# Eight batches through two attention blocks: batches as a pipeline across the batch boundary

### What is the reference?

```python
# x: (8, 1024, 256) f32
def attn(x, Wq, Wk, Wv, Wo):            # 16 query heads, 4 key/value heads, 64 wide
    q, k, v = heads(x @ Wq.T), heads(x @ Wk.T), heads(x @ Wv.T)
    q, k = apply_rope(q), apply_rope(k)
    scores = einsum('bhqd,bhkd->bhqk', q, repeat(k, 4)) / 8
    scores = where(causal_mask, -1e30, scores)
    threshold = top_k(scores, 64)[0][..., -1:]
    scores = where(scores < threshold, -1e30, scores)
    return merge(softmax(scores) @ repeat(v, 4)) @ Wo.T

def ffn(x, Wq, Wk, Wv, Wo, Wff):        # 16 heads, 16 wide
    q, k, v = split(x @ Wq), split(x @ Wk), split(x @ Wv)
    attn = softmax(einsum('bqd,bkd->bkq', q, k) / 16)
    z = l2_normalize(merge(einsum('bkq,bkv->bqv', attn, v)) @ Wo)
    z = l2_normalize(z @ Wff)
    return gelu(z)

x = x + attn(layernorm(x), ...)
x = x + ffn(layernorm(x), ...)
```

### Which lines change?

The loop body is turned: one turn of the loop now holds slots 6 to 17 of a batch (`AFT`), its second block, and slots 0 to 5 (`FORE`) of the next batch. Before the loop stand the first batch's start and its slots 0 to 5, behind it slots 6 to 17, the second block and the rest of the last batch.

- The next batch's norm is measured on VectorE in slot 11 and written in slot 12; it is transposed in slots 12 and 13. Its first k, q and v projections and ropes are made as group `HKV` in slots 13 to 16 (`early(j, again)`).
- The second block's output projection is made in slot 0 of the next batch, copied and squared by ScalarE in slot 1, L2-normed and transposed in slot 2, multiplied with Wff in slot 3, copied and squared in slot 4, and normed, put through Gelu and added in slot 5. `x_in` is copied to `acc` behind that, in GpSimd's slot 5.
- Buffers: the second block's `xnT` is now `probT`'s space (`xnT2`), `z` is `xn`, normed and put through Gelu in place, `znT` is half of `shared`; the squares go to a buffer of their own in bf16. Squares and Gelu of the second L2 norm read `z` in SBUF (before: the score banks); the store goes out from `xn`.
- The orders of the shared banks are kept by a class `Order`, for the part before the loop, one turn and the part behind it.

```diff
-def early(j):
+def early(j, again=True):
     g, h = divmod(j, GH)
     if h == 0 and GH <= j < HEADS:
         return [("q", g, 1, n) for n in range(2)]
-    if h == 0 or g + 1 >= HKV:
+    if h == 0 or j >= HEADS or g + 1 >= HKV + again:
         return []
...
+    return out + [("q", HKV, 1, n) for n in range(2)] if j == HEADS - 1 else out
+SPLIT = 6
+LAST_AT = 3
+NORM_AT = 12
+FORE, AFT = range(SPLIT), range(SPLIT, HEADS + 2)
...
         def _(pe):
...
+                if not t.aft:
+                    scores(0)
+                for j in js:
                     if 1 <= j <= HEADS:
                         flags(j - 1)
                     if j + 1 < HEADS:
                         scores(j + 1)
+                    if j == 0 and before:
+                        before_out()
                     if 1 <= j <= HEADS:
                         turn_probs(j - 1, 0)
                         turn_probs(j - 1, 1)
                     project_early(j)
+                    if j == LAST_AT and before:
+                        before_last()
...
+                    if j == NORM_AT and t.part != "end":
+                        turn_norm1(t)
+                    if j == LAST_AT - 1 and before:
+                        before_turned()
...
+            first = Turn("pre", 0, False)
+            turn_norm1(first)
+            heads(first, -1, "intro")
+            heads(first, 0, FORE)
+            with pe.Fori(0, B - 1) as b:
+                heads(Turn("loop", b, True), b, AFT)
+                second(Turn("loop", b, True), b)
+                heads(Turn("loop", b, False), b + 1, FORE)
+            final = Turn("end", B - 1, True)
+            heads(final, B - 1, AFT)
+            second(final, B - 1)
+            heads(Turn("end", B - 1, False), B, "out")
...
         def _(act):
...
+                        if j == NORM_AT and t.part != "end":
+                            deviation(t, "norm1")
+                        if j == 2 and before:
+                            before_norm(0)
+                        if j == LAST_AT + 2 and before:
+                            before_norm(1)
                         count(j, 0)
+                    if j == 1 and before:
+                        before_copied("out2", 0)
                     if j >= 2:
                         take_some(j - 2, range(2))
...
+                    if j == LAST_AT + 1 and before:
+                        before_copied("last", 2)
                     if j >= 2:
                         take_some(j - 2, range(2, ST))
+                    if j == LAST_AT and before:
+                        take_turned(znT, t, "last", znT_ready)
+                    if j == NORM_AT + 1 and t.part != "end":
+                        take_turned(xnT, t, "norm1", xnT_ready)
                     if j < HEADS:
                         count(j, 1)
...
+                    if j == LAST_AT + 2 and before:
+                        before_gelu()
                     if 1 <= j <= HEADS:
                         exponentials1(j - 1)
+                    if j == 1 and before:
+                        before_squares(0)
+                    if j == LAST_AT + 1 and before:
+                        before_squares(1)
...
         def _(dve):
...
+                    if j == 2 and before:
+                        before_inverse(0)
+                    if j == LAST_AT + 2 and before:
+                        before_inverse(1)
+                    if j == NORM_AT and t.part != "end":
+                        dve.wait_ge(stored, b * 16 + ONE)
+                        hold(dve)
+                        normalize(x_in, t, "norm1", (1,))
...
+                    if j == NORM_AT - 1 and t.part != "end":
+                        dve.wait_ge(x_loaded, b * 16 + 32)
+                        hold(dve)
+                        normalize(x_in, t, "norm1", (0,))
```

More of the change, by code:

```diff
@@ L92, in slot_scores @@
         out += [("scores", j + 1, i) for i in range(ST)]
-    out += early(j)
+    if j == 0 and before:
+        out += [("out2", n) for n in range(2)]
+    out += early(j, again)
+    if j == LAST_AT and before:
+        out += [("last", n) for n in range(2)]
     if j > GH and j % GH == 1:
@@ L109 @@
[L109 to L126, removed]
+def slot_turns(j, again=True, before=False):
+    out = []
+    if 1 <= j <= HEADS:
+        out += [("probs", j - 1, i, u) for i in range(ST) for u in range(TUSES[i])]
+    if j == NORM_AT and again:
+        out += [("norm1", u) for u in range(T_SEQ)]
+    if j == LAST_AT - 1 and before:
+        out += [("last", u) for u in range(T_SEQ)]
+    if j > GH and j % GH == 1:
+        out += [("o1", j // GH - 1, u) for u in range(OT)]
+    return out
@@ new lines, with over @@
+SPLIT = 6
+LAST_AT = 3
+NORM_AT = 12
+FIRSTS = [("scores", 0, i) for i in range(ST)]
+TAIL2 = [("out2", n) for n in range(2)] + [("last", n) for n in range(2)]
+MIDDLE = [("raw", u) for u in range(N_RAW)] + [("v2", n) for n in range(2)]
+INTRO = [("k", HKV, n) for n in range(2)] + [("q", HKV, qc, n) for qc in range(2) for n in range(2)]
+INTRO += [("v", HKV, n) for n in range(2)]
+def over(js, f, *more):
+    return [u for j in js for u in f(j, *more)]
+FORE, AFT = range(SPLIT), range(SPLIT, HEADS + 2)
@@ new lines, with __init__, place, before @@
+class Order:
+    def __init__(self, pre, aft, fore, end, weight=lambda use: 1):
+        loop = aft + fore
+        self.fore = set(fore)
+        self.lists = {"pre": pre, "loop": loop, "end": end}
+        self.at = {part: {u: k for k, u in enumerate(uses)} for part, uses in self.lists.items()}
+        self.weight = weight
+        self.n_pre, self.n_loop = len(pre), len(loop)
+        self.w_pre, self.w_loop = sum(map(weight, pre)), sum(map(weight, loop))
+        assert self.n_loop % 2 == 0
+    def place(self, t, use):
+        if t.part != "pre" and t.aft and use in self.fore:
+            return self.at["loop"][use] - self.n_loop
+        return self.at[t.part][use]
+    def before(self, t, use):
+        k = self.place(t, use)
+        return k if t.part == "pre" else self.n_pre + t.it * self.n_loop + k
+    def slot(self, t, use):
+        return (self.place(t, use) + (0 if t.part == "pre" else self.n_pre)) % 2
+    def in_slot(self, t, use):
+        k = self.place(t, use)
+        return k // 2 if t.part == "pre" else t.it * (self.n_loop // 2) + (self.n_pre + k) // 2
+    def done(self, t, use, more):
+        k = self.place(t, use) + more
+        if t.part == "pre":
+            return sum(map(self.weight, self.lists["pre"][:k])) if k >= 0 else k
+        base = self.w_pre + t.it * self.w_loop
+        if k >= 0:
+            return base + sum(map(self.weight, self.lists[t.part][:k]))
+        return base - sum(map(self.weight, self.lists["loop"][k:]))
@@ new lines @@
+@dataclass
+class Turn:
+    part: str
+    it: object
+    aft: bool
+S_ORDER = Order(INTRO + FIRSTS + over(FORE, slot_scores),
+                over(AFT, slot_scores) + MIDDLE,
+                FIRSTS + over(FORE, slot_scores, True, True),
+                over(AFT, slot_scores, False) + MIDDLE + TAIL2)
+NORM1, NORM2, LAST = [[(name, u) for u in range(T_SEQ)] for name in ("norm1", "norm2", "last")]
+T_ORDER = Order(NORM1 + over(FORE, slot_turns),
+                over(AFT, slot_turns) + NORM2,
+                over(FORE, slot_turns, True, True),
+                over(AFT, slot_turns, False) + NORM2 + LAST)
@@ L128, with ropes @@
+def ropes(js, again=True):
+    return [u for u in over(js, early, again) if u[0] != "v"]
+R_ORDER = Order([u for u in INTRO if u[0] != "v"] + ropes(FORE), ropes(AFT), ropes(FORE), ropes(AFT, False),
+                lambda use: 2 if use[0] == "k" else 1)
 RING2 = 3
@@ L320, in build, with s_use, s_slot, s_before @@
         block = ctx.enter_context(nc.Block())
[L323 to L343, removed]
+        def s_use(t, *use):
+            return S_ORDER.before(t, use)
+        def s_slot(t, *use):
+            return S_ORDER.slot(t, use)
+        def s_before(t, *use):
+            return S_ORDER.in_slot(t, use)
+        def t_use(t, *use):
+            return T_ORDER.before(t, use)
+        def t_slot(t, *use):
+            return T_ORDER.slot(t, use)
+        def t_before(t, *use):
+            return T_ORDER.in_slot(t, use)
+        def roped(t, use, more):
+            return R_ORDER.done(t, use, more)
+        def norm_no(t, name):
+            if t.part == "pre":
+                return 0
+            if t.part == "end":
+                return 1 + 2 * (B - 1)
+            return 1 + 2 * t.it + (1 if name == "norm2" else 0)
         def per_head(b, j):
@@ L533, in project_early @@
                 def project_early(j):
-                    for use in early(j):
+                    for use in early(j, t.part != "end"):
                         if use[0] == "k" and use[2] == 0:
@@ L563, in project_out, with before_out @@
                         last.then_inc(filled, 1)
[L566 to L571, removed]
+                def before_out():
```

(114 more changed lines are left out.)

462 lines of the change are left out of this document (243 added, 219 removed).

### What does the profiler show before the change?

How to read it: one execution, slowest core, us unless ns; L and a number is a source line. 1 busy time by engine, 2 the same in 40 slices (tenths; PEclk the granted TensorE clock), 3 DMA queues, 4 the chain that set the end, 5 groups by cost and what they waited for, 6 DMA issues and landing times. The chain is left out here.

```text
span 9721.5 us, 117814 instructions
## 1 busy us (share of the span) xinstructions
PE 6382.0 (66%) x30080; PEld 3898.8 (40%) x30080; DVE 7453.1 (77%) x17236; ACT 5431.5 (56%) x11120; POOL 4247.0 (44%) x2383
## 2 busy tenths in 40 slices
PE   5675756567567675666757757575675776756667
PEld 3454234352344523444235542353433444234442
DVE  6887768877588776888758877587875887768876
ACT  3555646456456564555645656464564565645656
POOL 4564046550456504555036650454513665045640
PEclk7777978779778797777877879777787787977778
DMA  0000100001000010000100001000010000100001
GB/s 25 5 6 2 70 18 5 5 2 70 18 5 6 2 70 18 5 5 2 70 18 5 6 2 70 18 6 5 2 70 18 6 6 2 70 18 5 6 15 61
DMA packets 99505, 198.41 MB, mean 20 GB/s; under 512 B 7552, under 2 KB 24320, under 8 KB 98560
## 3 DMA queue, kind: packets, MB, share of 16 engines
q1 hardware_dynamic: 98688, 189.50, 5.5%
HBM read 113.98 MB, written 75.50 MB: 19 GB/s over the span
## 5 line engine op out<-in xcount | busy, mean ns | idle before, releaser
L890 POOL TENSOR_SCALAR big<-big,limit 128x256 f32<-128x256 f32 (+6 forms) x896 | 2359.5, 2633 | 2135.4 <-DVE limit L1101 2135.4
L716 ACT ACTIVATE sign<-big,guess 128x256 bf16<-128x256 f32 (+6 forms) x2688 | 2185.3, 816 | 463.2 <-DVE guess L1048 268.3
L496 PE MATMUL banks<-kT,qT 128*128 128x512 f32 (+3 forms) x3072 | 1499.9, 620 | 901.2 <-DVE firsts L993 553.8
L529 PE MATMUL banks<-v,probT 128*128 128x64 f32 x9216 | 1369.1, 305 | 703.3 <-ACT probT L735 703.3
L529 PEld LDWEIGHTS banks<-v,probT 128*128 128x128 f32 x9216 | 1346.6, 227 | 772.4 <-ACT probT L735 528.4
L893 POOL TENSOR_TENSOR big<-big 128x256 f32<-128x256 f32 (+6 forms) x896 | 1445.7, 1613 | 74.8
L1297 DVE TENSOR_REDUCE nmax<-banks 128x1 f32<-128x1024 f32 x1024 | 1216.3, 1215 | 210.5 <-PE banks L626 203.0
L804 ACT ACTIVATE big<-banks,nmax 128x1024 f32<-128x1024 f32 x1024 | 1128.6, 1113 | 237.9 <-PE banks L639 189.1
L496 PEld LDWEIGHTS banks<-kT,qT 128*128 128x128 f32 x3072 | 616.2, 233 | 1516.3 <-DVE firsts L993 616.0
L735 ACT ACTIVATE probT<-banks 128x512 f32<-128x512 f32 (+3 forms) x1536 | 687.4, 486 | 899.2 <-PE banks L516 898.0
L752 ACT ACTIVATE spread<-mean_var 128x7 f32<-128x7 f32 x128 | 26.6, 208 | 1964.0 <-DVEq L1035 1964.0
(11 more groups left out here) (129 smaller groups left out, 7864.2 us busy)
## 6 DMA issues: line engine op xcount, KB each, us to landing
big<-q_stack SPq DMA_DIRECT2D x128, 256.0 KB
big<-k_stack SPq DMA_DIRECT2D x128, 256.0 KB
w<-in_w SPq DMA_DIRECT2D x32, 832.0 KB, 4.5
q_stack<-big SPq DMA_DIRECT2D x64, 256.0 KB, 2.5
k_stack<-big SPq DMA_DIRECT2D x64, 256.0 KB, 3.0
q_stack<-rope SPq DMA_DIRECT2D x64, 256.0 KB, 5.8
k_stack<-work SPq DMA_DIRECT2D x40, 256.0 KB, 7.2
x_in<-in_x SPq DMA_DIRECT2D x8, 1024.0 KB, 7.8
```

Source lines behind the costliest of these rows:

```text
L496: nc.tensor.matmul(score[s_slot(*use)][:, a:e], qT[:, h // 2, i * P:(i + 1) * P], kT[:, h % 2, a:e], start=True, stop=(e < n))
L529: last = nc.tensor.matmul(pv[j % 2][:, i * DH:(i + 1) * DH], probT[:, i % 2, m, :], v1[:, j // GH % 2, m, :], start=(m == 0), stop=(m == i))
L716: nc.scalar.activation(sign[:, n % 2, 0:(i + 1) * P], xs(j, i), ACT.Sign, bias=guess[:, j % 2, m, i:i + 1], accum_out=signs[:, j % 2, m, i ...
L890: nc.gpsimd.tensor_scalar(tile(rest, i), xs(j, i), limit[:, j % 2, i:i + 1], REMOVED, ALU.is_gt, ALU.mult).then_inc(over_ready, 1)
```

### What were the times without the change?

| what | before |
|---|---|
| median of three runs | 9783.87 us (9742.09 to 9823.52) |
| profiled execution, its own time | 9723.28 us |
| its span | 9721.5 us |
| mean granted TensorE clock | 0.79 |
| busy: PE, PE weight loads | 6382.0 us (66%), 3898.8 us (40%) |
| busy: VectorE (DVE) | 7453.1 us (77%) |
| busy: ScalarE (ACT) | 5431.5 us (56%) |
| busy: GpSimd (POOL) | 4247.0 us (44%) |

### What did the forecast say?

VectorE was taken to bound the slots and one serial chain the batch boundaries. 82 + 4 - 30 = 56 us, times 7 = 392 us; 9784 - 392 = 9392 us, called 9400 us with loop back edges; range 9290 to 9520 us.

### Did it help?

The kernel now needs 2.9% less time.

| what | before | after |
|---|---|---|
| median | 9803.69 us (9742.09 to 9850.88, 4 runs) | 9511.97 us (9461.39 to 9566.05, 4 runs) |
| ratio, 95% interval | | 0.9707 [0.9628, 0.9786] |
| profiled execution, span | 9723.28 us, 9721.5 us | 9461.39 us, 9459.3 us |
| mean granted clock | 0.79 | 0.795 |

What follows compares the result with a forecast made beforehand.

Steps and rivals of the forecast that it cites:

- the slots' limit (88% busy): Within the slots: VectorE bounds the kernel, busy 149.45 of 170 us, with TensorE at 71% and ScalarE at 59%.
- one chain of 82 us: Batch boundary: from second block's output projection to next batch's first scores, VectorE nearly idle; 82 us leave at 7 boundaries.
- 30 us a boundary: Slots: time added per boundary by the work moved into them, 30 us, set against the time removed.
- 17 for VectorE in full: Slots: VectorE's moved 17 us, counted in full because it has only 12% to spare there.
- 10 for half of ScalarE's 21: Slots: ScalarE's moved 21 us delays counts and exponentials that VectorE waits for; half counted, 10 us.
- 3 for TensorE's 51: Slots: TensorE's moved 51 us spreads over eight or so slots, each over a quarter idle; 3 us counted.
- nothing for GpSimd: Slots: GpSimd's 15 us from the boundary stretch, counted as adding nothing.
- the 4 us that it hoped for in slot 0: Old slot 0: loses the second query projection and the values ahead of head 1's scores, perhaps 4 us saved.
- The adverse case: Slots' chain: every moved piece lands on it, 89 us added for 86 removed, about 9805 us; chance of within 1%: 0.04.

### Why was the prediction right in direction, and which terms of its sum were short?

**The main cause, shown.** The kernel is faster because a serial chain of 82 us at each of seven batch boundaries, from the second block's output projection to the next batch's first scores, is gone. In the trace after, the first scores start at 7118.98, as the last value product ends at 7119.04. Over the seven boundaries 586.7 us left, the slots between them gained 315.9 us, and some 8 us came at the two ends. Putting back the next batch's norm and first projections alone made the boundary 33 us longer than in the changed kernel and left 1.2% of the 2.9%; putting back the second block's tail alone (output projection, L2 norms, Wff product, Gelu) made it 44 us longer and left 0.8%.

**What bounds the slots, and what lies at the boundary.** The prediction read VectorE as the slots' limit (88% busy) and the boundary as one chain of 82 us. The second was right to 2 us: 586.7 / 7 = 84 us left each boundary. The first was right on average and led to the miss, since a slot is a ring: VectorE gives guesses, ScalarE counts with them, VectorE waits for the second count, and before that count ScalarE copies what TensorE has transposed. In the profile before, VectorE already waited 265.6 us for these counts.

**The cost of the moved work.** The prediction counted 30 us a boundary: 17 for VectorE in full, 10 for half of ScalarE's 21, 3 for TensorE's 51, nothing for GpSimd. Less the 4 us that it hoped for in slot 0, that was 26 us. The slots grew by 315.9 / 7 = 45 us. This is the step that was mis-sized, in two of its terms.

- *ScalarE and TensorE, 13 us forecast, about 20 measured.* The 45 us less the rise of VectorE's own busy time (24.6 us, the median of the slots without a repeated search) leave 20. In the same medians slots 3, 4 and 13 hold that much (4.9 + 8.1 + 6.6 us), and VectorE is busy in them as long as before: there ScalarE's queue holds a copy that waits for TensorE ahead of the count that VectorE waits for. In slot 4 of batch 6 VectorE's idle time before that count rose from 3.55 to 12.06 us; over the kernel its waits for counts rose from 265.6 to 385.9 us, 41 us of it in slot 0. With those copies moved behind the count, and the Wff product behind the value products, these waits were 275.3 us again and the slots with the tail's work lost 57.8 us, while the slots with the start's work kept their sum. The time, 0.9625 of before against 0.9707, points the same way, and the two intervals overlap. Spare time of an engine does not make a product free; its place in the queue decides as well.
- *VectorE, 17 us forecast, 24.6 measured.* The moved instructions are about 14 us of that (the windows that the forecast was read from hold some 3 us of scores). The rest is that the same work takes longer: 7526.7 us against 7453.1, or 10.5 us a boundary. Not half of these 73.6 us are in the two large moved groups (14 us in the layer norm's write, 18 in the L2 norm's scaling); 34 us are in an instruction that did not move, the masking of the scores by the threshold (L1178 before, 962 ns on average; L1387 after, 995 ns). By line and form, the scaling by the first L2 norm and the two uses of the layer norm's write, before and then after (busy us, mean ns of one):

```profile
L951 DVE TENSOR_SCALAR xn<-x_in,mv,rstd 128x256 f32<-128x256 f32 x64 | 21.4, 409 | 0.3
L951 DVE TENSOR_SCALAR xn<-acc,mv,rstd 128x256 f32<-128x256 f32 x64 | 21.4, 408 | 0.3
L1312 DVE TENSOR_SCALAR xn<-big,rnrm 128x256 f32<-128x256 f32 x64 | 17.5, 348 | 0.3
```

```profile
L1426 DVE TENSOR_SCALAR xn<-xn,rnrm 128x256 f32<-128x256 f32 x64 | 36.1, 634 | 0.3
L1165 DVE TENSOR_SCALAR xn<-x_in,mv,rstd 128x256 f32<-128x256 f32 x64 | 35.8, 632 | 0.3
L1165 DVE TENSOR_SCALAR xn<-acc,mv,rstd 128x256 f32<-128x256 f32 x64 | 21.4, 406 | 0.3
```

The two that moved into slots went from 409 and 348 ns to 632 and 634 on average; the one that stayed outside them kept 406. The averages hide two kinds. The layer norm's write in the changed kernel, eight instructions each time (min/median/max ns), while GpSimd was idle and while it was busy; then GpSimd and VectorE in the second case, and the same for the L2 norm's scaling:

```profile
L1165 DVE TENSOR_SCALAR xn<-x_in,mv,rstd x8: 407/409/414, 1888.6 to 1890.9; 128x256 f32<-128x256 f32 x8
L1165 DVE TENSOR_SCALAR xn<-x_in,mv,rstd x8: 400/406/2509, 5451.2 to 5456.4; 128x256 f32<-128x256 f32 x8
5453.31 2.34 POOL L1064 TENSOR_TENSOR big<-big 128x1024 f32<-128x1024 f32 x1
5451.22 5.56 DVE L1165 TENSOR_SCALAR xn<-x_in,mv,rstd 128x256 f32<-128x256 f32 x8
7218.21 2.08 POOL L1064 TENSOR_TENSOR big<-big 128x896 f32<-128x896 f32 x1
7220.27 3.76 POOL L1061 TENSOR_SCALAR big<-big,limit 128x1024 f32<-128x1024 f32 x1
7218.43 4.71 DVE L1426 TENSOR_SCALAR xn<-xn,rnrm 128x256 f32<-128x256 f32 x8
```

In batches where GpSimd was idle none of the eight writes took over 414 ns. In the five batches where it was busy two of eight took about 1.18 and 2.51 us and the others 0.40 to 0.41; of the scalings beside GpSimd two of eight took about 1.20 and 2.01 us (three of eight in one batch), the others 0.34 to 0.35. Each of the twelve that took over 2 us ended 0.15 us after a GpSimd addition (L1064) that it ran beside. The Trainium skill, page "SBUF — State Buffer", section "SBUF: two separate sides", says that VectorE and GpSimd share a pair of ports under an exclusive lock, which a VectorE instruction needs in a two-port mode or with two operands in SBUF, and which its holder keeps for a whole instruction. The trace agrees for these twelve. It does not show a lock for whole instructions beside GpSimd's other operation (L1061): in the last rows above, six scalings of 0.34 us ran inside its 3.76 us. No run here took GpSimd away.

**Slot 0.** The prediction hoped for 4 us where the second query projection and the values left slot 0. It grew by 1.4 us a batch instead. Before, VectorE used the time until ScalarE's first count to rotate those queries, and then waited for the count for 0.81 us; after, it waits for the count for 5.94 us (batch 1 before, batch 6 after).

**The sum.** 82 + 4 - 30 = 56 us a boundary and 9400 us were forecast; 42 us and 9512 us came, inside the range of 9290 to 9520 us but 8 us from its edge. In the two profiled runs the sum came to 83.8 - 45.1 - 1.2 = 37.5 us a boundary, the last term for the two ends of the kernel. The adverse case, every moved piece in full on the slots' chain (89 us), was twice what came.

### What carries over to other kernels?

Work that is moved from an idle stretch into a pipeline costs by where it stands in each engine's queue, and not by the engine's spare share alone: list, for each piece, what the engine would wait for there and what waits behind it, and put it behind the instruction that the slowest engine waits for. Time the moved instructions at what their kind takes inside the busy stage (here 632 ns on average instead of 409), not at what they take alone, and expect the instructions that were there to get longer too (here by as much again). And measure halves of such a change together as well as apart, for they need not add up (here 1.2% and 0.8% apart, 2.9% together).

### What did the runs show of the hardware that was not expected?

TensorE's granted clock falls 336 times from 2.4 to 1.2 GHz in the 9459 us of the changed kernel, and where the low stretches fall changes the length of slots with the same work. Slot 3 of batch 5 takes 48.1 us in the changed kernel and 58.9 us in the kernel whose next norm and first projections were put back at the boundary, though the slot's work is the same. The same 107 matmuls of that slot, first with those put back, then in the changed kernel:

```profile
6221.60:6241.40 19.80, 19.71 (x107) 19.71 (x108) 15.76 (x27) 5.31 (x12) 5.07 (x4) 0.57 0.01 2
```

```profile
6126.40:6138.10 11.70, 11.63 (x107) 11.63 (x108) 11.31 (x16) 5.08 (x12) 5.09 (x4) 1.00 0.01 3
```

At a granted clock of 0.57 they take 19.8 us, at 1.00 11.7 us, and ScalarE's second count stands behind them: that is 8 of the 11 us. In both kernels TensorE had idled for over 2 us ahead of the stretch (2.21 and 2.52), and a low stretch had ended some 7 us before it; in one the clock then held and in the other it fell. The Trainium skill, page "TensorE: Matmul & The Clock Gate", section "Part 1: The HAM clock gate (the "warmup" mystery)", says that the gate knows only half and full rate; by that rule the 0.57 is mostly half rate, as these two rows have it.

Other batches agree. In the changed kernel slot 3 took 48.1 us in batches 4, 5 and 6, at a granted clock of 0.85 over the slot, and 58.8 us in batch 2, at 0.73. With the norm and first projections put back it took 54.5 us at 0.78 (batch 6) and 56.2 to 58.9 us at 0.72 to 0.73 (batches 2, 4, 5 and 7). Slot 3 makes 29 of the 47 us by which slots 0 to 7 were longer in that kernel than in the changed one, with the same work.

So the clock is likely a part of why the two halves of the change do not add up (1.2% and 0.8% alone, 2.9% together), and no run shows how large a part. It stays open, too, why slots 0 to 7 were 81 us longer than before with the tail's products and copies left out, and 63 us longer with the whole tail put back at the boundary.
